# Value weights joined ahead of the mixtures, causal zeros by POOL selects, maxima from wide to narrow, turned queries in the ring of score banks

## The chip, the cores and the metric

One Trainium2 chip, all 8 cores. Each pair of cores gets one of four batches of 512 tokens, and every core holds all the weights and computes its whole batch alone; nothing is exchanged. The metric is the time of the slowest core on the device, in microseconds (us).

## The reference, cut to what matters

A stack of blocks on x of shape 512 x 128 (per core): half a block of causal attention with a mixture of 8 experts, a plain attention, the same half block again, a mixture of sparse attentions ("mosa"), four layers of an additive attention with MLPs, and the mixture of sparse attentions again.

```python
x = x + 0.5 * _L0_ffn_ref(_layernorm(x))   # causal attention, then 8 experts
x = x + _L0_attn_ref(_layernorm(x))        # plain attention
x = x + 0.5 * _L0_ffn_ref(_layernorm(x))   # the same weights again
x = x + 0.5 * _L1_ffn_ref(_layernorm(x))   # mosa
x = x + _L1_attn_ref(_layernorm(x))        # additive attention, depth 4
x = x + 0.5 * _L1_ffn_ref(_layernorm(x))   # mosa, the same weights again
...
scores = jnp.where(causal, scores, -1e9)                 # in _L0_ffn_ref: 16 heads of 8, 512 tokens
out = jnp.einsum('bhqk,bkhd->bqhd', softmax(scores), v)
...
AV = jnp.einsum('bekm,bemd->bekd', A, V)                 # in _L1_ffn_ref: V = Xg @ Wqkv[e][:, 2*HP:]
AV = AV * topk_vals[..., None]                           # 8 experts, 64 tokens each of 512
Xpre = jnp.einsum('bekj,eji->beki', AV, Wo)
```

## The kernel before, in words

The program is a sequence of parts, each with its own block of instructions for every engine, written in order by hand: `setup`, `attention` ("mla1", causal), `experts` ("moe1"), `attention` ("att", plain), `attention` ("mla2", causal), `experts` ("moe2"), `mosa` ("mosa1"), `additive`, `mosa` ("mosa2"). Between parts every engine waits until all five have left the one before (`enter`, `leave`). `keep_clock` (L133) issues matmuls on zeros whose results nobody reads, where TensorE would wait.

**Attention.** 16 heads are worked on as 8 pairs p; two pairs make a quad g. All five engines run one list of steps (`timed`, L458 to L475), each step with a due time in units of an eighth of a pair; the list is sorted by due time, and every engine issues the steps it takes part in, in that order. For pair p:
- `turn_max` (L781): TensorE turns queries and keys of the pair (8 transposes into bank 0), three ScalarE copies bring them to SBUF (L597, L603). This runs about two pairs ahead, and only for pairs up to 7, so that the last pairs have none.
- `max` (L807 on TensorE, L714 on VectorE): the scores of one head j and one tile t of 128 queries against the keys that they may see, 128 (t + 1) wide in a causal stage; VectorE adds the mask and takes the row maximum. Three banks (S1) in turn, four t by two j in a pair, t from 0 to 3.
- `max_rows` (L533 to L542): POOL splits the 8 columns of maxima in three bf16 parts and writes them in the query rows, so that the score matmul subtracts them.
- `turn_q` (L781): TensorE turns the queries with these parts, in bank 0 too; VectorE copies them out (L723).
- `score` (L827): rounds r = 0 to 5 of a causal pair. A round fills one of three banks (S2) with keys in rows and queries in columns: rounds 0 and 1 are key tile 0 (512 wide) of the two heads, rounds 2 and 3 are key tiles 1 and 3 (384 and 128), rounds 4 and 5 key tile 2 (256). After each block a matmul of an identity with a mask (L830) adds -1e30 to the 128 columns on the diagonal. ScalarE takes the exponential of the round (L614).
- `av` (L842): values times probabilities of four heads, per quad, in four parts by key tile, in the order 0, 1, 3, 2; then the output copy on ScalarE (L619, `av_out`), the turning back (L851, `o`) and the normalisation on VectorE (L729, L732).

At the end of a causal stage POOL forms the base of the residual, y (L551 to L557), after its last `max_rows`; VectorE adds the projection to it (L748).

**Experts.** TensorE begins a stage with 8 `keep_clock` matmuls (L1125) while the root mean squares are formed, then turns h and runs gates, `up` and `down`.

**Mosa.** Each expert has 64 chosen tokens; two experts share the partitions. After the softmax the probabilities are turned (L1608), the values are multiplied with them (L1618, `AVT`), copied by ScalarE and VectorE (L1369, L1475), multiplied with the output weights (L1629, `PRE`), scaled by the softmax's inverse sums (L1376 on ScalarE, L1479 on VectorE), and scattered to the tokens (L1639). In mosa1 some folding of later weights stands between (`fold_rows` on TensorE, L1843 and L1847; `fold_act_rows` on ScalarE, L1916 to L1918).

## Time and profile before

| | us |
|---|---|
| median of 3 runs | 472.38 |
| lowest and highest run | 459.59 and 492.42 |
| the profiled execution | 459.42 |
| its span (slowest core, from first to last instruction) | 457.6 |
| the first causal stage (mla1), its first exponential of scores starts at | 26.39 |
| the second (mla2), from its first exponential of scores to the sum of y | 197.36 to 243.30 |

The profiled execution is near the lowest run, and all times below are of it. The page lists busy time per engine over the whole span; the other views look at a stretch or at single instructions. A matmul's duration holds the time until its result has landed; the distance between two starts is what it costs the queue.

### The profile page before, as it was taken

How to read it: one execution, taken by the hardware profiler on the slowest of the kernel's cores; microseconds unless marked ns; L12 is line 12 of the kernel's file. 1: busy time of each engine (PE TensorE's matmuls, PEld its weight loads, DVE VectorE, ACT ScalarE, POOL GpSimd, SP SyncE). 2: the span in 40 equal slices, each digit the busy share in tenths (PEclk: the TensorE clock that was granted, in tenths of full speed). 3: DMA queues.
4: the chain of work that ended last, by engine and by line, in shares of the span. 5: the costliest groups of instructions: out<-in, count | busy, mean ns of one | idle time of the engine just before them, and what ended most of it. 6: DMA issues, size and time to landing. Idle time of an engine off the chain costs nothing.

```text
span 457.6 us, 9097 instructions; the slowest of 8 cores (453.4 to 457.6 us)
## 1 busy us (share of the span) xinstructions
PE 415.5 (91%) x3159; PEld 259.3 (57%) x3159; DVE 286.2 (63%) x1089; ACT 229.7 (50%) x504; POOL 121.6 (27%) x310
## 2 busy tenths in 40 slices
PE   7979888999899998979889999999899999897896
PEld 3545445677333323545445677776687878572275
DVE  5877634338988752967735337954758585838742
ACT  1677762425499865677763334334263636250121
POOL 4121151531011030121141003401535263546000
PEclk9999999999999999999999999999999999999899
DMA  5750000000000000000000870000000000000000
GB/s 111 178 174 2 3 1 0 1 1 2 0 2 0 2 1 1 0 2 2 1 2 4 246 181 35 0 3 1 2 2 0 1 2 0 2 0 1 0 3 24
DMA packets 13949, 11.40 MB, mean 25 GB/s; under 512 B 1288, under 2 KB 12880, under 8 KB 13904
## 3 DMA queue, kind: packets, MB, share of 16 engines
q1 hardware_dynamic: 13216, 10.50, 8.6%
q8 instruction: 25, 0.41, 0.4%
q10 hardware_dynamic: 688, 0.33, 0.3%
q14 instruction: 20, 0.16, 0.1%
HBM read 10.56 MB, written 0.26 MB: 24 GB/s over the span
## 4 chain that ended last, share of the span: by engine, by line
PE 58%; DVE 22%; issue 7%; ACT 6%; POOL 5%; DMA 1%; DVEq 0%; ACTq 0%; POOLq 0%
PE bank L1157 6%; PE bank L842 6%; PE bank L133 5%; PE bank L1142 5%; PE bank L781 3%; DVE masked L714 3%; PE bank L827 3%; PE bank L2420 3%; PE bank L2454 3%; DVE att_rowmax L717 3%; PE bank L807 3%; DVE mosa_work L1419 3%; DVE mosa_best L1417 2%; PE bank L2380 2%; PE bank L771 2%
## 5 line engine op out<-in xcount | busy, mean ns | idle before, releaser
L714 DVE CUSTOM_DVE_ANT_0 masked<-bank,mask_wide 128x128 bf16<-128x128 f32 (+3 forms) x128 | 57.4, 487 | 23.8 <-PE bank L807 23.0
L133 PE MATMUL bank<-blank 128*128 128x512 bf16 x245 | 64.9, 383 | 4.1 <-DVE mosa_work L1419 3.3
L614 ACT ACTIVATE mla_probs<-bank 128x512 f32<-128x512 f32 (+1 forms) x96 | 48.0, 531 | 24.6 <-PE bank L830 23.3
L717 DVE TENSOR_REDUCE att_rowmax<-bank 128x1 f32<-128x512 f32 x64 | 40.6, 682 | 8.1 <-PE bank L807 8.1
L614 ACT ACTIVATE att_probs<-bank 128x512 f32<-128x512 f32 x64 | 35.1, 616 | 11.2 <-PE bank L827 10.9
L133 PEld LDWEIGHTS bank<-blank 128*128 128x128 bf16 x245 | 22.4, 101 | 26.1 <-DVE mosa_work L1419 7.3
L807 PE MATMUL bank<-attn_kT,mla_qT_max 128*128 128x128 bf16 (+3 forms) x128 | 34.4, 301 | 2.3 <-DVE mla_rowmax L714 1.4
L1157 PEld LDWEIGHTS bank<-expert_w,moe_hidden 128*128 128x128 f32 x256 | 30.6, 192 | 7.8 <-issue 5.7
L827 PE MATMUL bank<-mla_qT,attn_kT 128*128 128x512 bf16 (+3 forms) x128 | 33.5, 300 | 0.0
L1038 ACT ACTIVATE moe_hidden<-bank 128x512 f32<-128x512 f32 x32 | 17.2, 597 | 30.0 <-PE bank L1142 29.9
L1095 DVE SCALAR_TENSOR_TENSOR y<-bank,moe_gates,y 128x128 f32<-128x128 f32 x48 | 13.5, 344 | 29.0 <-PE bank L1157 29.0
L1157 PE MATMUL bank<-expert_w,moe_hidden 128*128 128x128 f32 x256 | 31.0, 276 | 0.4 <-ACT moe_hidden L1038 0.4
L781 PE MATMUL bank<-identb,attn_q_parts 128*128 128x128 bf16 x192 | 18.8, 220 | 13.0 <-POOL attn_q_parts L542 9.9
L1142 PE MATMUL bank<-moe_hT,expert_w 128*128 128x512 f32 x64 | 29.9, 595 | 0.0
L781 PEld LDWEIGHTS bank<-identb,attn_q_parts 128*128 128x128 bf16 x192 | 12.1, 97 | 28.7 <-POOL attn_q_parts L542 19.4
L603 ACT COPY attn_kT<-bank 64x512 bf16<-64x512 bf16 x48 | 27.9, 580 | 0.3
L807 PE MATMUL bank<-attn_kT,att_qT_max 128*128 128x512 bf16 x64 | 23.7, 381 | 1.9 <-DVE att_rowmax L717 1.4
L827 PE MATMUL bank<-att_qT,attn_kT 128*128 128x512 bf16 x64 | 23.9, 383 | 1.1 <-ACT att_probs L614 0.8
L830 PE MATMUL bank<-mask_kq,identb 128*128 128x128 bf16 x128 | 24.5, 219 | 0.0
L533 POOL CAST mla_nm_hi<-mla_rowmax 128x8 bf16<-128x8 f32 x16 | 3.0, 189 | 80.0 <-DVE mla_rowmax L714 80.0
L842 PE MATMUL bank<-mla_probs,attn_v_ones 128*32 128x512 f32 (+3 forms) x256 | 21.8, 441 | 0.0
L827 PEld LDWEIGHTS bank<-mla_qT,attn_kT 128*128 128x128 bf16 x128 | 12.5, 98 | 9.4 <-issue 2.9
(406 smaller groups left out, 866.3 us busy)
## 6 DMA issues: line engine op xcount, KB each, us to landing
...
```

Of the source, the lines that this page charges most:

```text
L133: pe.matmul(bank[:, :], k.blank[:, 0:P], k.blank[:, :], start=True, stop=True)
L603: ins = act.copy(kT[own, p % KEY_BUFS, i - 1, :], TK[own, :])
L614: act.activation(probs[:, g % 2, 2 * (p % 2) + j, at[kt]:at[kt] + w], S2[n % 3][:, 0:w], ACT.Exp).then_inc(probs_sb.sem, 1)
L714: dve.tensor_tensor_reduce(k.masked[:, n % 4, 0:keys(t)], S1[n % 3][:, 0:keys(t)], k.mask_wide[:, N - keys(t):N], 1.0, NEG, ALU.add, ALU.m ...
L717: dve.tensor_reduce(row, S1[n % 3][:, 0:keys(t)], AX.X, ALU.max).then_inc(max_read.sem, 1)
L781: ins = pe.transpose(dst[:, P * t:P * t + P], parts[:, t, 2 * p:2 * p + 2, :].rearrange("p h s -> p (h s)"), k.identb[:, :])
L807: ins = pe.matmul(S1[n % 3][:, 0:keys(t)], qT_max[:, p % QUERY_BUFS, P * t:P * t + P], kT[:, p % KEY_BUFS, j, 0:keys(t)], start=True, stop ...
L827: ins = pe.matmul(out[:, col:col + w], kT[:, p % KEY_BUFS, j, P * kt:P * kt + P], qT[:, buf, p % 2, q_from(kt):N], start=True, stop=not ca ...
L830: ins = pe.matmul(out[:, col:col + P], k.identb[:, :], k.mask_kq[:, :], start=False, stop=True)
L842: ins = pe.matmul(AV[32 * j:32 * j + 32, q_from(kt):N], v_ones[:, kt, 4 * g + j, :], probs[:, g % 2, j, at[kt]:at[kt] + w], start=kt == ke ...
L1142: ins = pe.matmul(hid_bank(e, c)[:, :], w1[:, e, P * c:P * c + P], hT[:, :], start=True, stop=True)
L1157: ins = pe.matmul(dst, hidden[:, e % 2, c, P * t:P * t + P], w2[:, e, c, :], start=c == 0, stop=c == CH - 1)
```

## The change

- **Joined value weights.** In moe1 TensorE turns the value weights of the 8 mosa experts (`turn_values`), in moe2 it multiplies them with the output weights (`join_values`); ScalarE copies both out, the second over the value columns of `w_qkv`. Both stand where 8 `keep_clock` matmuls stood. In mosa the step `AVT` with its two copies goes, and `PRE` is now the probabilities times the joined values. In mosa1 `fold_rows` 3 comes after `PRE`, with one `keep_clock` and no longer three.
- **Causal zeros.** The mask matmuls (L830) go. After each exponential POOL sets what lies above the diagonal in the round's blocks to zero (`select_step`), and the value matmuls wait for that. Their due time is later by 0.7 (0.5 in the last quad).
- **Maxima wide to narrow.** In causal stages t runs from 3 to 0.
- **Row parts on POOL.** The first two parts are written straight to the query rows: four operations, not six. This holds in the plain attention too.
- **Turned queries.** In causal stages they no longer use bank 0 but take the next of the three S2 banks, as an entry between the score rounds, and each entry waits for the third one before it.

```diff
@@ attention
+        def max_tile(i):
+            return NT - 1 - i if causal else i
...
-            timed += [(first + 2 * t + j, ("max", p, t, j)) for t in range(NT) for j in range(2)]
+            timed += [(first + 2 * i + j, ("max", p, i, j)) for i in range(NT) for j in range(2)]
             timed += [(first + 7.1, ("max_rows", p)), (first + 10.9, ("turn_q", p)), (first + 11.9, ("turn_q_out", p))]
             timed += [(first + START + r * 8 / R, ("score", p, r)) for r in range(R)]
+            timed += [(first + START + (r + 1) * 8 / R, ("select", p, r)) for r in range(R)]
...
-            timed += [(e + (1.5 if final else 2.3), ("av", g, kt)) for e, kt in zip(ends, key_order)]
+            behind = 2.0 if final and causal else 1.5 if final else 3.0 if causal else 2.3
+            timed += [(e + behind, ("av", g, kt)) for e, kt in zip(ends, key_order)]
...
-        in_x = ("x_turned", "turn_max", "turn_q")
+        in_x = ("x_turned", "turn_max") if causal else ("x_turned", "turn_max", "turn_q")
+        in_s2 = [s for s in steps if s[0] == "score" or causal and s[0] == "turn_q"]
+        place_s2 = {s: i for i, s in enumerate(in_s2)}
...
+        def s2_bank(*step):
+            return S2[place_s2[step] % 3]
+
+        def wait_s2_free(eng, *step):
+            i = place_s2[step] - 3
+            if i < 0:
+                return
+            was = in_s2[i]
+            if was[0] == "turn_q":
+                eng.wait_ge(q_sb.sem, q_sb(0, was[1] + 1))
+            else:
+                eng.wait_ge(probs_sb.sem, probs_sb(0, R * was[1] + was[2] + 1))
...
-                    pool.tensor_copy(nm_hi[:, hs, :], rowmax[:, hs, :]).then_inc(max_part.sem, 1)
+                    pool.tensor_copy(rows(0), rowmax[:, hs, :]).then_inc(max_part.sem, 1)
...
+                def select_step(b, p, r):
+                    n, g = R * p + r, p // 2
+                    kts = [c[1] for c in rounds[r]]
+                    own = probs[:, g % 2, 2 * (p % 2) + rounds[r][0][0], :]
+                    blocks = own.rearrange("p (b c) -> p b c", c=P)
+                    first, last = at[kts[0]] // P, at[kts[-1]] // P
+                    own = blocks[:, first:last + 1:max(last - first, 1), :]
+                    pool.wait_ge(probs_sb.sem, probs_sb(b, n + 1))
+                    pool.affine_select(out=own, in_=own, compare_op=ALU.is_ge, fill=0.0, base=0,
+                                       pattern=[[0, len(kts)], [1, P]], channel_multiplier=-1).then_inc(causal_sb.sem, 1)
...
                 def score_step(b, p, r):
...
-                    if n >= 3:
-                        pe.wait_ge(probs_sb.sem, probs_sb(b, n - 2))
+                    wait_s2_free(pe, "score", p, r)
...
-                                        qT[:, buf, p % 2, q_from(kt):N], start=True, stop=not causal)
-                        if causal:
-                            ins = pe.matmul(out[:, col:col + P], k.identb[:, :], k.mask_kq[:, :],
-                                            start=False, stop=True)
+                                        qT[:, buf, p % 2, q_from(kt):N], start=True, stop=True)
...
-                    pe.wait_ge(probs_sb.sem, probs_sb(b, R * (2 * g + 1) + done + 1))
+                    ready = causal_sb if causal else probs_sb
+                    pe.wait_ge(ready.sem, ready(b, R * (2 * g + 1) + done + 1))
@@ experts
+def turn_values(pe, k, banks):
+    for g in range(2):
+        for i in range(VALUE_GROUP):
+            ins = pe.transpose(banks[g][:, D * i:D * i + D], k.w_qkv[:, VALUE_GROUP * g + i, 2 * D:3 * D], k.ident[:, :])
+        ins.then_inc(k.values_ps, 1)
+def join_values(pe, k, banks):
+    for g in range(2):
+        for i in range(VALUE_GROUP):
+            e = VALUE_GROUP * g + i
+            ins = pe.matmul(banks[g][:, D * i:D * i + D], k.w_vT[:, e, :], k.w_out[:, e, :], start=True, stop=True)
+        ins.then_inc(k.values_ps, 1)
+def copy_values(act, k, banks, base, dst):
+    for g in range(2):
+        act.wait_ge(k.values_ps, base + g + 1)
+        act.copy(dst[:, VALUE_GROUP * g:VALUE_GROUP * g + VALUE_GROUP, :],
+                 banks[g][:, :].rearrange("p (e d) -> p e d", d=D)).then_inc(k.values_sb, 1)
...
-                keep_clock(pe, k, bank[7], 8)
+                if name == "moe1":
+                    turn_values(pe, k, VALUES)
+                else:
+                    join_values(pe, k, VALUES)
@@ mosa
-                act.wait_ge(s_aps, 1)
-                act.copy(avT[:, 0, :, :].rearrange("p a d -> p (a d)"), AVT[0][:, 0:HN]).then_inc(s_asb, 1)
...
-                dve.wait_ge(s_aps, 2)
-                dve.tensor_copy(avT[:, 1, :, :].rearrange("p a d -> p (a d)"), AVT[1][:, 0:HN]).then_inc(s_asb, 1)
...
-                        ins = pe.matmul(AVT[e2][:, MK * i:MK * i + MK], v[rows, i, :], probsT[rows, i, :],
-                                        start=True, stop=True)
...
-                if make_rot:
-                    fold_rows(pe, k, SCORES[0], 3)
-                pe.wait_ge(s_asb, 2)
                 pe.wait_ge(s_scatter, PAIRS)
...
-                    ins = pe.matmul(PRE[h][half, at:at + D], avT[:, e % 2, i, :], w_out[:, e, :], start=True, stop=True)
+                    ins = pe.matmul(PRE[h][half, at:at + D], probsT[half, i, :], v[half, i, :], start=True, stop=True)
...
-                keep_clock(pe, k, AVT[0], 3)
+                if make_rot:
+                    fold_rows(pe, k, SCORES[0], 3)
+                    keep_clock(pe, k, bank[6], 1)
+                else:
+                    keep_clock(pe, k, bank[6], 3)
```

The order on TensorE in the first causal stage, before, from the maximum ahead of a turning of queries to the last scores of the pair in work (L807 are maxima, L781 turnings of queries `q_parts` and keys `k_parts`, L827 scores, L830 masks; bank4 to bank6 are the ring of scores):

```order
L807 MATMUL bank7<-attn_kT,mla1_qT_max 128x256 [waits mla1_max_read]
...
L781 MATMUL bank0<-identb,attn_q_parts 128x128 [waits mla1_k_sb,mla1_max_rows]
L781 MATMUL bank0<-identb,attn_q_parts 128x128 x3
L807 MATMUL bank1<-attn_kT,mla1_qT_max 128x256 [waits mla1_max_read]
L827 MATMUL bank5<-mla1_qT,attn_kT 128x256 [waits mla1_probs_sb]
L830 MATMUL bank5<-mask_kq,identb 128x128
L807 MATMUL bank2<-attn_kT,mla1_qT_max 128x384 [waits mla1_max_read]
L827 MATMUL bank6<-mla1_qT,attn_kT 128x256 [waits mla1_probs_sb]
L830 MATMUL bank6<-mask_kq,identb 128x128
L807 MATMUL bank7<-attn_kT,mla1_qT_max 128x384 [waits mla1_max_read]
```

The same stretch after (L838 are maxima, L812 turnings, L860 scores):

```order
L838 MATMUL bank2<-attn_kT,mla1_qT_max 128x512 [waits mla1_max_read]
L860 MATMUL bank6<-mla1_qT,attn_kT 128x384 [waits mla1_probs_sb]
L860 MATMUL bank6<-mla1_qT,attn_kT 128x128
L838 MATMUL bank7<-attn_kT,mla1_qT_max 128x384 [waits mla1_max_read]
L812 MATMUL bank4<-identb,attn_q_parts 128x128 [waits mla1_probs_sb,mla1_max_rows]
L812 MATMUL bank4<-identb,attn_q_parts 128x128 x3
L838 MATMUL bank1<-attn_kT,mla1_qT_max 128x384 [waits mla1_max_read]
L860 MATMUL bank5<-mla1_qT,attn_kT 128x256 [waits mla1_probs_sb]
...
L838 MATMUL bank2<-attn_kT,mla1_qT_max 128x256 [waits mla1_max_read]
L860 MATMUL bank6<-mla1_qT,attn_kT 128x256 [waits mla1_probs_sb]
```

The turned queries moved from bank0 to bank4, one of the ring; the score of 256 after them goes to bank5, which round 2 of the same pair had, and the next to bank6, which round 3 had. The maxima ahead of the turning are 512 and 384 wide instead of 256.

POOL in the first causal stage, before, from the last pair's row parts to the end:

```order
L533 CAST mla1_nm_hi<-mla1_rowmax 128x8 [waits mla1_max_read]
L535 TENSOR_TENSOR mla1_nm_rest<-mla1_rowmax,mla1_nm_hi 128x8 [waits mla1_max_part]
L537 COPY attn_q_parts<-mla1_nm_hi 128x2x4
L539 CAST mla1_nm_mid<-mla1_nm_rest 128x8 [waits mla1_max_part]
L541 TENSOR_TENSOR attn_q_parts<-mla1_nm_rest,mla1_nm_mid 128x2x4 [waits mla1_max_part]
L542 COPY attn_q_parts<-mla1_nm_mid 128x2x4
L551 TENSOR_SCALAR w_qkv_in<-w_qkv_in 128x128 [waits att_weights_in]
L553 TENSOR_TENSOR mla1_scale<-mla1_var,mla1_half2 128x4
L556 TENSOR_SCALAR y<-x,mla1_mv,mla1_scale 128x128 [waits mla1_scale_done]
L556 TENSOR_SCALAR y<-x,mla1_mv,mla1_scale 128x128 x3
```

And after:

```order
L557 TENSOR_TENSOR mla1_nm_rest<-mla1_rowmax,attn_q_parts 128x8 [waits mla1_max_part]
L559 CAST attn_q_parts<-mla1_nm_rest 128x2x4 [waits mla1_max_part]
L561 TENSOR_TENSOR attn_q_parts<-mla1_nm_rest,attn_q_parts 128x2x4 [waits mla1_max_part]
L572 AFFINE_SELECT mla1_probs<-mla1_probs 128x128 [waits mla1_probs_sb] x2
L572 AFFINE_SELECT mla1_probs<-mla1_probs 128x2x128 [waits mla1_probs_sb] x2
L572 AFFINE_SELECT mla1_probs<-mla1_probs 128x128 [waits mla1_probs_sb] x4
L572 AFFINE_SELECT mla1_probs<-mla1_probs 128x2x128 [waits mla1_probs_sb] x2
L572 AFFINE_SELECT mla1_probs<-mla1_probs 128x128 [waits mla1_probs_sb] x2
L582 TENSOR_SCALAR w_qkv_in<-w_qkv_in 128x128 [waits att_weights_in]
L584 TENSOR_TENSOR mla1_scale<-mla1_var,mla1_half2 128x4
L587 TENSOR_SCALAR y<-x,mla1_mv,mla1_scale 128x128 [waits mla1_scale_done]
```

Twelve selects (two pairs) now stand between the last row parts and the work on y.

## Rows read from the trace of the kernel before

**Rows 1.** The page: granted clock of TensorE in 40 slices, in tenths.
```profile
PEclk9999999999999999999999999999999999999899
```
**Rows 2.** Busy time of each engine in one stretch of the second causal stage.
```profile
core 7: us, PE busy (x) PEld busy (x) DVE busy (x) ACT busy (x) POOL busy (x), PEclk, DMA share, GB/s
206.85:218.44 11.59, 10.59 (x113) 6.11 (x116) 8.26 (x37) 9.25 (x20) 2.19 (x12) 1.00 0.01 2
```
**Rows 3.** Who waited for whom, 24 to 70 us (total, times, longest).
```profile
PE bank L781 <- POOL attn_q_parts L542: 4.9, 8, 1.1
```
**Rows 4.** Timeline, start and us: POOL and TensorE around one turning of queries.
```profile
28.09 0.19 POOL L533 CAST mla_nm_hi<-mla_rowmax 128x8 bf16<-128x8 f32 x1 [4.05 <-DVE mla_rowmax L714]
...
29.41 0.40 PE L781 MATMUL bank<-identb,attn_q_parts 128*128 128x128 bf16 x4 [1.15 <-POOL attn_q_parts L542]
29.64 0.27 PE L807 MATMUL bank<-attn_kT,mla_qT_max 128*128 128x256 bf16 x1
29.75 0.27 PE L827 MATMUL bank<-mla_qT,attn_kT 128*128 128x256 bf16 x1
29.86 0.22 PE L830 MATMUL bank<-mask_kq,identb 128*128 128x128 bf16 x1
29.92 0.33 PE L807 MATMUL bank<-attn_kT,mla_qT_max 128*128 128x384 bf16 x1
```
**Rows 5.** Timeline of ScalarE in the first causal stage.
```profile
26.39 0.60 ACT L614 ACTIVATE mla_probs<-bank 128x512 f32<-128x512 f32 x1 [2.47 <-PE bank L830]
...
27.35 0.62 ACT L614 ACTIVATE mla_probs<-bank 128x512 f32<-128x512 f32 x1
27.84 1.17 ACT L603 COPY attn_kT<-bank 64x512 bf16<-64x512 bf16 x2
29.04 1.79 ACT L614 ACTIVATE mla_probs<-bank 128x512 f32<-128x512 f32 x4
...
37.76 0.60 ACT L614 ACTIVATE mla_probs<-bank 128x512 f32<-128x512 f32 x1 [1.60 <-PE bank L830]
...
60.85 1.30 ACT L614 ACTIVATE mla_probs<-bank 128x512 f32<-128x512 f32 x2 [1.16 <-PE bank L830]
...
65.08 2.34 ACT L614 ACTIVATE mla_probs<-bank 128x256 f32<-128x256 f32 x5 [0.22 <-PE bank L830]
```
**Rows 6.** The chain that ended last: one block of outputs (384 and 128 wide).
```profile
35.89 1.00 PE bank L842 x16
```
**Rows 7.** Groups of POOL by line and form: busy us, mean ns, idle before.
```profile
L556 POOL TENSOR_SCALAR y<-x,mla_mv,mla_scale 128x128 f32<-128x128 f32 x8 | 6.3, 798 | 0.2
...
L553 POOL TENSOR_TENSOR mla_scale<-mla_var,mla_half 128x4 f32<-128x4 f32 x2 | 2.0, 1017 | 0.0
...
L274 POOL TENSOR_SCALAR_AFFINE_SELECT mask_wide<-mask_wide 128x128 f32<-128x128 f32 x1 | 0.3, 292 | 0.1
```
**Rows 8.** Timeline at the end of the second causal stage.
```profile
238.46 0.66 ACT L614 ACTIVATE mla_probs<-bank 128x256 f32<-128x256 f32 x2 [0.45 <-PE bank L830]
...
243.30 0.80 DVE L748 TENSOR_TENSOR y<-bank,y 128x256 f32<-128x256 f32 x2 [1.40 <-PE bank L880]
```
**Rows 9.** Timeline of the last steps of the two mixtures (mosa1, then mosa2).
```profile
314.75 1.11 PE L1618 MATMUL bank<-mosa_probsT,mosa_v 64*128 64x64 f32 x16
...
315.79 0.61 PE L1843 MATMUL bank<-add_q_side 128*128 128x2 f32 x4
...
316.88 1.09 PE L1629 MATMUL bank<-mosa_w_out,mosa_avT 128*64 128x128 f32 x16
316.99 0.17 ACT L1916 ACTIVATE add_rows<-bank 128x1 f32<-128x1 f32 x1 [0.75 <-PE bank L1847]
...
317.64 0.63 ACT L1376 ACTIVATE mosa_pre<-bank,mosa_inverse 128x128 f32<-128x128 f32 x2 [0.27 <-PE bank L1629]
...
318.75 1.49 PE L1639 MATMUL bank<-mosa_pre,mosa_scatter 128*128 128x128 f32 x11
...
447.06 1.11 PE L1618 MATMUL bank<-mosa_probsT,mosa_v 64*128 64x64 f32 x16
...
448.70 0.55 PE L1629 MATMUL bank<-mosa_w_out,mosa_avT 128*64 128x128 f32 x6 [0.52 <-DVE mosa_avT L1475]
```

78 lines of the change are left out of this document (39 added, 39 removed).

## The prediction

> **What bounds the kernel now.** I read the page first: the granted clock of TensorE is 9 tenths or more in every slice but one of the last [rows 1], so it runs at its 2.4 GHz level and the clock is no problem yet. Then the stretches of one causal stage. In 11.59 us, which is two head pairs at full load, the engines are busy for 10.59 (PE), 8.26 (DVE), 9.25 (ACT) and 2.19 us (POOL) [rows 2]: nobody is full, so a pair of 5.8 us is set by a chain of waits and not by an engine. The list of waits shows which: TensorE's turning of the queries (L781) waits 8 times for POOL, 4.9 us in one stage [rows 3]. TensorE works in order, so the maxima that stand behind that turning are late too, VectorE starves, and the next row maxima are late. The loop is: VectorE's last maximum, 1.3 us of POOL (28.09 to 29.41), TensorE, the copy on VectorE, two 384 and two 512 wide maxima on VectorE, POOL again [rows 4].
>
> The pulse of the stage is the start of each pair's first exponential: 26.39, 37.76 two pairs later, 60.85 after four more, and 65.35 for the eighth pair (the row at 65.08 begins with a short exponential of the pair before, some 0.27) [rows 5]. So pairs take 5.69, 5.77 and 4.50 on average: 38.96 us from the first to the last, 5.57 each. The second causal stage repeats this pattern.
>
> **Causal stages, the pairs.** Edits: eight masking matmuls per pair go from TensorE (each moves the queue on by 0.06, 29.86 to 29.92 [rows 4]: 0.48 us per pair, 7.7 in all); the maxima run from 512 wide to 128 wide; POOL's chain has four operations instead of six; the turned queries take an entry in the ring of three score banks. What each does to the loop:
> - With narrow maxima last, the work that TensorE has issued ahead of the turning is 512, 512 and 384 wide, and no longer 128, 128 and 256. VectorE chews on it while POOL works, so POOL's chain is hidden behind VectorE. Without that starving VectorE needs only its own work, 4.13 us per pair (8.26 by two [rows 2]), and the old loop no longer sets the pace.
> - What is late next is the ring. The entry for the turned queries stands between rounds 3 and 4. So round 4 now needs the exponential of round 2 to have been read out (before: round 1), and round 5 that of round 3. ScalarE has three copies in between. Counting from a pair's first score matmul: first exponential at 0.42 (0.38 of matmul and a semaphore), the second 0.96 later at 1.38, two copies from 1.87, the third exponential 1.20 later at 3.07, done at 3.67; the fourth starts at 3.56, done at 4.16 [rows 5]. So TensorE can issue round 4 at 3.7 and round 5 at 4.2; behind it stand a 256 wide maximum and round 5 itself (0.11 each) and eight turnings (0.23 per four [rows 4]), and the next pair's first score comes at 4.85.
> - Where the first part of a quad's outputs (512 wide, four matmuls) stands between rounds 4 and 5, add what such a block holds of the chain: 1.00 [rows 6], less the part of the wait for the fourth exponential that it covers: 3.7 + 0.11 + 1.0 + 0.22 + 0.46 = 5.5. In the pairs with the other parts and the output copy on ScalarE, the copy (0.47, as 0.96 less 0.49 [rows 5]) delays the fourth exponential and the blocks delay the second by about 0.25: 4.85 + 0.72 = 5.6.
> - The copies on ScalarE stand in the first five pairs only. The last two are free of them, and I give them VectorE's 4.15.
> Sum: 4.85 + 5.5 + 5.6 + 5.5 + 5.6 + 4.15 + 4.15 = 35.35, against 38.96: 3.6 less per stage, 7.2 for two. Bounds: from nothing (the ring's waits just replace POOL's) to ScalarE full, 4.3 us per full pair without and 4.75 with the output copy (the four exponentials of 0.49, two short ones of some 0.3, copies 0.47 + 1.20 [rows 5]): 22.4 for five pairs and 8.3 for the light two, 8.3 less per stage. I take 3.6, what the walk through the queues gives; it is also near the middle.
>
> **Start and end of the causal stages.** The first turning of the queries comes 0.3 us earlier (two of six operations fall out of a chain of 1.3), and the first scores no longer stand behind a turning that waited for the query copy because of a shared bank, some 0.4; I take 0.7 per stage, 1.4 together; bounds 0 and 2. At the end every output block waits for POOL's select. One select of 128x128 took 292 ns [rows 7]; with two semaphores that is 0.35, and 0.15 of it shows. More costly is what is queued behind the selects on POOL: the base of the residual (a power of 1.02 us, then four normalisations of 0.80 [rows 7]), which before ran at leisure and now begins after the last select. From the end of the last exponential (238.46 + 0.66 = 239.12) the sum that needs it started 4.18 us later, at 243.30 [rows 8]. Now POOL needs 0.35 + 1.02 + 3.15 + 0.2 = 4.7. So 0.5, and 0.15, is lost in the second stage, 0.2 more in the first, which has another scaling on POOL (wqkv) in front: +1.5 together. Bounds: 0.3 and 3.
>
> **The mixtures (mosa).** The value weights are joined with the output weights, so one step of products and its two copies fall out. In the second, the output step moves from 448.70 to 447.06, where the dropped step began: 1.64 less [rows 9]. In the first 316.88 - 314.75 = 2.1 would go, but the row folding (four small matmuls) now stands behind the output products, and ScalarE takes its three results before it scales its half. By the rows: products from 314.75 for 1.04 (until the folding's 315.79), the folding 1.09 (to 316.88), ScalarE's three results 0.38 (316.99 to 317.64, less the 0.27 idle), its scaling 0.63 [rows 9]; that ends at 317.9 or 318.0, where 318.75 stood: 0.8 less. Together -2.4; bounds -1.5 and -3.7. The price is paid in the expert stages: eight transposes, and later eight products, in place of eight keep-warm matmuls while TensorE waits there anyway, and two ScalarE copies, as wide as those of which two took 1.17 [rows 5], ahead of one that is on the path: +0.1; bounds 0 and 1.
>
> **The plain attention** has POOL's shorter chain too: 8 times 0.3 at most. It waits for POOL only in its first pairs: -0.4.
>
> **Sum.** -7.2 - 1.4 + 1.5 - 2.4 + 0.1 - 0.4 = -9.8. The profiled execution took 459.42 us for a span of 457.6; so 449.6. The median shown, 472.38, is over three runs from 459.59 to 492.42 and the profile lies at the lowest; I predict for such a run.
>
> **Rivals.**
> - The ring takes back all that the loop gives: pairs as before. For it speaks that round 4 would wait until 3.7 of a pair that takes some 5.7, and each semaphore I left out adds to it; against it, that the last two pairs have no copies. -9.8 + 7.2 = -2.6: 456.8.
> - ScalarE runs full: the bound above, 16.5 instead of 7.2: 440.3. For it speaks 9.25 busy of 11.59; against it the ring of three banks, of which the queries now hold one.
> - Slower: POOL becomes the bound. POOL needs 1.2 per pair for the row parts and then eight 128 wide blocks of select. At 292 ns a block it has 3.5, well under a pair. But L556, as wide and also float32, took 798 [rows 7]. At that price a pair costs POOL 7.6, 2.0 over the mean pair of before, on 14 pairs: +28, less the 2.6: 485. It decides from (5.57 - 1.2) / 8 = 0.55 us per block. The trace speaks for 0.29, but on idle neighbours: those selects ran at the start, and not beside VectorE's maxima.
> The Trainium skill (GPSIMD Engine Reference, Specifications) says that POOL's SBUF interfaces are shared with VectorE, with contention where VectorE uses both ports or reads two SBUF inputs. By that rule this rival would get its price; the masked maxima read one operand from SBUF and one from PSUM, so I see no more than a small chance for it.
> - TensorE's clock falls, now that it has less to do. Every slice shows the full level with 10.59 of 11.59 busy [rows 1, 2], and nothing lower to compare; a fall over the two stages would add TensorE's own work once more, about 4 us on each of 14 pairs, +50. Also a slower end.
>
> **Numbers.** Forecast 0.45; ring 0.26; ScalarE full 0.20; POOL the bound 0.06; clock 0.03. The 80% range goes from 442 to 459. "2%" (about what a measurement can tell from no change here) is 9.2 us, under 450.2. My forecast sits on that edge: six tenths of it and all of the ScalarE case are faster, with 0.01 of the ring case: 0.48. Slower 0.09. Same 0.43.
>
> **What would show it.** Right: first exponentials 4.8 to 5.6 apart at full load, about 4.2 in the last two pairs; TensorE's longest waits inside a pair in front of rounds 4 and 5, on ScalarE; no starving of VectorE after the turned queries; selects near 0.3 and 0.4 us; the y sum in both causal ends waiting for POOL. Wrong: TensorE still waiting a microsecond for POOL in front of the turning; selects over 0.5 us; a granted clock under 1 in the causal stages; pairs at 5.5 or more throughout, which would be the ring.

## The result and the profile after

The changed kernel's profiled execution took 454.73 us (span 452.9) where the one before took 459.42 (span 457.6): 4.7 us less, the forecast was 9.8 less. The ratio of the times is 0.9896, 95% interval 0.9867 to 0.9924: 1.0% faster, and the whole interval is within 2%. In some executions a die runs at a lower clock and takes longer; ratios leave these out, and lengths and spans are read on cores whose clock was undisturbed over what is read.

Since that is little, I read lengths of stages. From the first projection of the second causal stage to the first up product of the expert stage behind it, before and after (timelines of TensorE):

```profile
182.83 1.99 PE L771 MATMUL bank<-w_mla,mla_xT 128*128 128x256 f32 x8 [0.30 <-ACT mla_xT L574]
...
248.67 3.68 PE L1142 MATMUL bank<-moe_hT,expert_w 128*128 128x512 f32 x8
```

```profile
181.15 1.99 PE L802 MATMUL bank<-w_mla,mla_xT 128*128 128x256 f32 x8 [0.30 <-ACT mla_xT L605]
...
245.41 5.38 PE L1209 MATMUL bank<-moe_hT,expert_w 128*128 128x512 f32 x8
```

That is 65.84 and 64.26 us. The eight cores of one execution agree on this length within 0.06 us, so it tells edits apart that the whole time cannot; I call it **the stage length** below. The second row of each has a second finding: the same eight products took 3.68 us before and 5.38 now.

The page after: POOL's slices, and the granted clock, which now has a second 8 (slice 22, the start of that expert stage; compare [rows 1]). The stretch below it is on the slow products of core 1: there the granted clock was at half, the 1.2 GHz level.

```profile
POOL 3144464621011020144563003501545353637000
PEclk9999999999999999999998999999999999999899
...
core 1: us, PE busy (x) PEld busy (x) DVE busy (x) ACT busy (x) POOL busy (x), PEclk, DMA share, GB/s
246.20:249.40 3.20, 3.20 (x5) 1.28 (x4) 2.22 (x19) 2.41 (x4) 0.00 (x0) 0.50 0.19 18
```

The price can be read within this one execution. From the first up product to the end of the expert stage (the first instruction of mosa1 on TensorE) the five cores with 5.38 took 31.72 us and the three with 3.68 took 30.51, as all eight did before: 1.21 us.

Two pairs at full load of the second causal stage (the answer to [rows 2]), and the list of waits from 182 to 246 us (total, times, longest):

```profile
core 1: us, PE busy (x) PEld busy (x) DVE busy (x) ACT busy (x) POOL busy (x), PEclk, DMA share, GB/s
205.97:217.51 11.54, 9.77 (x97) 5.07 (x100) 8.32 (x36) 9.31 (x19) 5.38 (x20) 1.00 0.00 1
```

```profile
PE bank L860 <- ACT mla_probs L645: 3.0, 6, 0.8
PE bank L812 <- POOL attn_q_parts L561: 2.8, 5, 0.7
```

TensorE has 0.8 us less to do in two pairs, POOL 3.2 more, and the two pairs take 11.54 us instead of 11.59: nearly all that TensorE was relieved of has become waiting. The wait for POOL's row parts was 4.5 us in this stage before (4.9 in the first, [rows 3]) and is 2.8 now, and a wait for the exponentials has appeared, 3.0.

ScalarE in the first causal stage, the answer to [rows 5]:

```profile
26.33 0.60 ACT L645 ACTIVATE mla_probs<-bank 128x512 f32<-128x512 f32 x1 [1.65 <-PE bank L860]
...
31.20 0.60 ACT L645 ACTIVATE mla_probs<-bank 128x512 f32<-128x512 f32 x1 [0.39 <-PE bank L860]
...
36.91 0.60 ACT L645 ACTIVATE mla_probs<-bank 128x512 f32<-128x512 f32 x1 [0.39 <-PE bank L860]
...
62.58 2.39 ACT L645 ACTIVATE mla_probs<-bank 128x256 f32<-128x256 f32 x5 [0.16 <-PE bank L860]
```

The pulse is 4.87 us for the first pair, 5.71 for the second, and the eighth starts at 62.91 (62.58 and a short exponential): 36.58 us for seven pairs, before 38.97. In the second stage the pairs start at 195.39, 200.26, 205.97, 211.81, 217.51, 222.90, 227.71 and 231.97, so the seven take 4.87, 5.71, 5.84, 5.70, 5.39, 4.81 and 4.26: 36.58, where they took 38.60 before (197.36 to 235.95).

One pair with a 512 wide output block, on TensorE and then on ScalarE:

```profile
213.81 0.40 PE L812 MATMUL bank<-identb,attn_q_parts 128*128 128x128 bf16 x4 [0.69 <-POOL attn_q_parts L561]
214.05 0.33 PE L838 MATMUL bank<-attn_kT,mla_qT_max 128*128 128x384 bf16 x1
215.10 0.28 PE L860 MATMUL bank<-mla_qT,attn_kT 128*128 128x256 bf16 x1 [0.73 <-ACT mla_probs L645]
215.31 1.07 PE L873 MATMUL bank<-mla_probs,attn_v_ones 128*32 128x512 f32 x8
216.31 0.28 PE L838 MATMUL bank<-attn_kT,mla_qT_max 128*128 128x256 bf16 x1
216.43 0.27 PE L860 MATMUL bank<-mla_qT,attn_kT 128*128 128x256 bf16 x1
```

```profile
216.74 0.39 ACT L645 ACTIVATE mla_probs<-bank 128x256 f32<-128x256 f32 x1 [0.93 <-PE bank L860]
217.51 0.60 ACT L645 ACTIVATE mla_probs<-bank 128x512 f32<-128x512 f32 x1 [0.39 <-PE bank L860]
218.01 0.58 ACT L628 COPY mla_qT_max<-bank 128x512 bf16<-128x512 bf16 x1
218.95 0.60 ACT L645 ACTIVATE mla_probs<-bank 128x512 f32<-128x512 f32 x1 [0.36 <-PE bank L860]
```

TensorE waits 0.69 us for POOL, 0.73 ahead of round 4 (215.10), and only then comes the output block, which holds round 5 back to 216.43; so ScalarE idles 0.93. The next pair's second exponential (218.95) waits again, behind the next block.

Selects on POOL, by form (busy us, mean ns), and the end of the second stage (to [rows 8]):

```profile
L572 POOL TENSOR_SCALAR_AFFINE_SELECT mla_probs<-mla_probs 128x128 f32<-128x128 f32 x64 | 18.1, 292 | 9.2 <-ACT mla_probs L645 8.5
L572 POOL TENSOR_SCALAR_AFFINE_SELECT mla_probs<-mla_probs 128x256 f32<-128x256 f32 x32 | 12.8, 407 | 11.0 <-ACT mla_probs L645 10.4
```

```profile
234.79 0.66 ACT L645 ACTIVATE mla_probs<-bank 128x256 f32<-128x256 f32 x2 [0.75 <-PE bank L860]
...
236.90 3.14 POOL L587 TENSOR_SCALAR y<-x,mla_mv,mla_scale 128x128 f32<-128x128 f32 x4
...
240.07 0.76 DVE L779 TENSOR_TENSOR y<-bank,y 128x256 f32<-128x256 f32 x2 [1.71 <-POOL y L587]
```

The sum waits for POOL, 4.62 us behind the end of the last exponential (235.45). And the mixtures, to [rows 9]:

```profile
312.66 1.09 PE L1682 MATMUL bank<-mosa_v,mosa_probsT 64*64 64x128 f32 x16
...
315.84 3.84 PE L1696 MATMUL bank<-mosa_pre,mosa_scatter 128*128 128x128 f32 x32 [0.79 <-ACT mosa_pre L1441]
...
444.04 1.09 PE L1682 MATMUL bank<-mosa_v,mosa_probsT 64*64 64x128 f32 x16
...
445.91 0.38 PE L1696 MATMUL bank<-mosa_pre,mosa_scatter 128*128 128x128 f32 x1
```

From the dropped step's place to the scatter it was 4.00 us in the first and is 3.18: 0.82 less. In the second the dropped step began at 447.06 ([rows 9]) and the products begin at 444.04, 3.02 us ahead; the scatter begins at 450.58 before and 445.91 now, 4.67 ahead: 1.65 less.

### The profile page after: what moved, and what is told of

Its sections match the earlier page's. It is cut to its first block, busy times and chain, and to the rows that moved or that the text cites. A ratio compares the mean times of both kernels' runs of the same rounds, so it can differ in the third digit from the quotient of the medians.

```text
span 452.9 us, 8808 instructions; the slowest of 8 cores (448.2 to 452.9 us)
## 1 busy us (share of the span) xinstructions
PE 408.3 (90%) x3005; PEld 250.2 (55%) x3005; DVE 286.0 (63%) x1087; ACT 230.4 (51%) x506; POOL 144.9 (32%) x356
## 4 chain that ended last, share of the span: by engine, by line
PE 58%; DVE 19%; ACT 12%; issue 4%; POOL 4%; DMA 1%; POOLq 1%; DVEq 0%; ACTq 0%
PE bank L873 7%; PE bank L1224 6%; PE bank L1209 6%; PE bank L133 5%; PE bank L860 4%; ACT mla_probs L645 4%; PE bank L2477 3%; PE bank L2511 3%; DVE att_rowmax L748 3%; PE bank L838 3%; DVE mosa_work L1484 3%; ACT attn_kT L634 3%; DVE mosa_best L1482 2%; PE bank L812 2%; DVE masked L745 2%
## 5 line engine op out<-in xcount | busy, mean ns | idle before, releaser
L745 DVE CUSTOM_DVE_ANT_0 masked<-bank,mask_wide 128x512 bf16<-128x512 f32 (+3 forms) x128 | 57.4, 488 | 18.5 <-PE bank L838 17.1
L133 PE MATMUL bank<-blank 128*128 128x512 bf16 x227 | 60.8, 383 | 4.1 <-DVE mosa_work L1484 3.3
L645 ACT ACTIVATE mla_probs<-bank 128x512 f32<-128x512 f32 (+1 forms) x96 | 47.0, 530 | 19.7 <-PE bank L860 18.8
L838 PE MATMUL bank<-attn_kT,mla_qT_max 128*128 128x512 bf16 (+3 forms) x128 | 35.5, 302 | 2.2 <-DVE mla_rowmax L745 1.3
L860 PE MATMUL bank<-mla_qT,attn_kT 128*128 128x512 bf16 (+3 forms) x128 | 31.6, 301 | 6.4 <-ACT mla_probs L645 5.9
L572 POOL TENSOR_SCALAR_AFFINE_SELECT mla_probs<-mla_probs 128x128 f32<-128x128 f32 (+1 forms) x96 | 30.2, 330 | 20.2 <-ACT mla_probs L645 18.8
L133 PEld LDWEIGHTS bank<-blank 128*128 128x128 bf16 x227 | 20.7, 101 | 24.5 <-DVE mosa_work L1484 7.3
L1209 PE MATMUL bank<-moe_hT,expert_w 128*128 128x512 f32 x64 | 31.6, 624 | 0.0
L838 PE MATMUL bank<-attn_kT,att_qT_max 128*128 128x512 bf16 x64 | 23.7, 381 | 1.9 <-DVE att_rowmax L748 1.6
L860 PE MATMUL bank<-att_qT,attn_kT 128*128 128x512 bf16 x64 | 23.9, 383 | 1.1 <-ACT att_probs L645 0.8
L812 PE MATMUL bank<-identb,attn_q_parts 128*128 128x128 bf16 x192 | 18.7, 220 | 6.7 <-POOL attn_q_parts L561 5.5
L838 PEld LDWEIGHTS bank<-attn_kT,mla_qT_max 128*128 128x128 bf16 x128 | 12.1, 97 | 18.0 <-issue 8.7
L860 PEld LDWEIGHTS bank<-mla_qT,attn_kT 128*128 128x128 bf16 x128 | 11.6, 97 | 18.5 <-ACT mla_probs L645 13.5
L812 PEld LDWEIGHTS bank<-identb,attn_q_parts 128*128 128x128 bf16 x192 | 13.1, 98 | 15.8 <-POOL attn_q_parts L561 10.7
```

Of the source, the lines that this page charges most:

```text
L133: pe.matmul(bank[:, :], k.blank[:, 0:P], k.blank[:, :], start=True, stop=True)
L572: pool.affine_select(out=own, in_=own, compare_op=ALU.is_ge, fill=0.0, base=0, pattern=[[0, len(kts)], [1, P]], channel_multiplier=-1).the ...
L645: act.activation(probs[:, g % 2, 2 * (p % 2) + j, at[kt]:at[kt] + w], s2_bank("score", p, r)[:, 0:w], ACT.Exp).then_inc(probs_sb.sem, 1)
L745: dve.tensor_tensor_reduce(k.masked[:, n % 4, 0:keys(t)], S1[n % 3][:, 0:keys(t)], k.mask_wide[:, N - keys(t):N], 1.0, NEG, ALU.add, ALU.m ...
L812: ins = pe.transpose(dst[:, P * t:P * t + P], parts[:, t, 2 * p:2 * p + 2, :].rearrange("p h s -> p (h s)"), k.identb[:, :])
L838: ins = pe.matmul(S1[n % 3][:, 0:keys(t)], qT_max[:, p % QUERY_BUFS, P * t:P * t + P], kT[:, p % KEY_BUFS, j, 0:keys(t)], start=True, stop ...
```

## The experiments

Lengths in one table: the first causal stage (on cores that began their projections before 9.0 us), the second one, the mean span of all core executions with a mean granted clock of 0.98 and up, the ratio with its interval where there is one, and on how many of these cores in the profiled execution the granted clock fell at the start of the first and of the second expert stage, with a loss of over 0.8 us.

| kernel | first | second | mean span | ratio | clock falls |
|---|---|---|---|---|---|
| before | 67.43 | 65.84 | 454.6 to 455.4 | 1 | 0/8, 0/8 |
| changed | 65.31 | 64.25 | 450.7 | 0.9896 | 1/8, 5/8 |
| e1 keep-warm | 65.57 | 65.30 | 451.1 | | 0/4, 0/4 |
| e2 join alone | 67.41 | 65.84 | 453.9 | | 5/6, 0/6 |
| e3 attention alone | 65.32 | 64.26 | 452.5 | | 0/8, 4/8 |
| e4 queries in bank 0 | | 65.05 | 452.6 | | |
| e5 wide last | 67.66 | 66.60 | 455.4 | 1.0015 [0.9994, 1.0036] | 0/6, 0/6 |
| e6 selects alone | 69.75 | 67.12 | 458.1 | 1.006 [1.0031, 1.0089] | 1/8, 0/8 |
| e7 base early | 64.88 | 64.05 | 449.2 | | 2/6, 0/6 |
| e8 masks on PE | 64.82 | 63.62 | 448.7 | | 0/4, 0/4 |
| e9 block ahead | 63.64 | 62.58 | 447.6 | 0.9857 [0.9821, 0.9894] | 5/8, 1/8 |
| e10 blocks apart | 63.17 | 62.12 | 446.4 | 0.9828 [0.9789, 0.9868] | 4/8, 3/8 |
| e11 last block later | 62.84 | 62.00 | 445.0 | 0.9784 [0.9755, 0.9814] | 2/6, 0/6 |
| e12 selects twice | 67.85 | 66.6 to 67.6 | 455.4 | 1.0022 [1.0006, 1.0038] | 4/8, 1/8 |
| e13 masks, blocks moved | 63.85 | 62.65 | 446.4 | 0.9837 [0.9801, 0.9873] | 5/8, 0/8 |
| e14 all moved | 62.38 | 61.56 | 443.1 | 0.9763 [0.9730, 0.9797] | 2/8, 0/8 |
| e15 all moved, warm | 62.37 | 61.57 | 442.9 | 0.9742 [0.9661, 0.9823] | 1/8, 0/8 |

Where the cores of a run differ, the first two columns have the shortest. The granted clock also fell inside causal stages. In e6's second stage three cores at 1.00 have 67.12; on the other five it fell (0.79 on average from 229 to 237 us) and they have 68.7. In e12's, three cores have 66.6 and the five on which it fell 67.0 to 67.6. In the first stage it fell on all eight cores of e6, on all those of e12 that the column counts, and on four of six in e5 (not on those shown). So the 69.75 of e6 and the 67.85 of e12 each hold such a fall.

**e1: keep-warm matmuls back at the expert stages.**

```diff
                     join_values(pe, k, VALUES)
+                keep_clock(pe, k, bank[5], 8)
```

> The changed kernel with eight 512-wide keep-warm matmuls put behind the joining products of the second expert stage (those that the change replaced). Theory (TensorE's clock): the first eight up products of that stage take 3.68 us again on every core, with a granted clock of 1.00, in place of 5.38 us at 0.86; the stage is 1.4 us shorter and the kernel 1.4 us faster than the changed kernel, ratio to before 0.987. Rival (the joining products and the ScalarE copies behind them hold the stage up by themselves, or the drop at this place is chance): the eight products stay at 5.38 us on several cores and the ratio stays at 0.9896.

TensorE of one core (core 1):

```profile
242.68 1.89 PE L133 MATMUL bank<-blank 128*128 128x512 bf16 x8
...
246.27 3.68 PE L1210 MATMUL bank<-moe_hT,expert_w 128*128 128x512 f32 x8
```

The products are back at 3.68 us on all four undisturbed cores. That does not show that the keep-warm matmuls did it: e7, e11 and e14 below have none there and no fall in the second expert stage either (0/6, 0/6, 0/8). The price I did not expect: the eight themselves take 1.7 us (242.68 to 244.41), 0.7 of it fits into waits, and the first up product comes 1.05 us later. The edit also puts eight into the first expert stage, where they cost 0.26 us. Gain and price cancel (mean span 451.1 against 450.7).

**e2 and e3: the two halves of the change.** In e2 the attention is that of before with the joined weights; in e3 the functions `experts` and `mosa` are those of before, all else changed.

> The kernel before with the joined value weights alone (expert stages and mixtures of the changed kernel, attention as before). Theory: the mixtures give 2.5 us, the clock at the start of the second expert stage takes 1.4 back, so 1.1 us faster, ratio 0.9975. Rival (the clock drop belongs to the changed end of the attention stage, with its longer wait of TensorE, and not to the join): no drop here, 2.5 us faster, ratio 0.9945.

> The changed kernel with the expert stages and mixtures of before (no joined weights, keep-warm matmuls back): the attention edits alone. Theory: 1.65, 0.2 and 1.6 us gained in the three attention stages and no clock drop, so 3.5 us faster than before, ratio 0.9925, which is more than the attention edits keep in the whole change if the join starts the drop. Rival (the drop comes with the later end of the attention stage): the first up products of the second expert stage take 5.4 us here too and only 2.1 us is left, ratio 0.9955.

e2: mean span 1.3 us under before, nearly my 1.1, but by another way: no fall in the second expert stage, and one in the first, where the transposes stand, on five cores of six. e3: mean span 2.7 us under before, stages as in the whole change, and in the second expert stage a fall on four cores of eight, though all eight keep-warm matmuls are there:

```profile
244.83 5.38 PE L1201 MATMUL bank<-moe_hT,expert_w 128*128 128x512 f32 x8
```

So the rival is right about e3: the fall does not need the join, and my reading that the join "replaced the keep-warm" fell.

**e4, e5, e6: what the three attention edits are worth apart.**

```diff
-        in_x = ("x_turned", "turn_max") if causal else ("x_turned", "turn_max", "turn_q")
+        in_x = ("x_turned", "turn_max", "turn_q")
-        in_s2 = [s for s in steps if s[0] == "score" or causal and s[0] == "turn_q"]
+        in_s2 = [s for s in steps if s[0] == "score"]
...
-            return s2_bank("turn_q", p)[:, 0:256].bitcast(BF16) if causal else XQ
+            return XQ
...
-                    if causal:
-                        wait_s2_free(pe, "turn_q", p)
-                    else:
-                        wait_x_free(pe, x_was)
+                    wait_x_free(pe, x_was)
```

This is e4. e5 is one line, and e6 is both:

```diff
         def max_tile(i):
-            return NT - 1 - i if causal else i
+            return i
```

> The changed kernel with the turned queries back in bank 0, which they share with the turning for the maxima, so that the three score banks hold scores alone. Theory (the ring sets the pace of the changed loop, as the prediction walked it): rounds 4 and 5 wait for one exponential earlier, pairs get shorter by up to 0.4 us, 2 to 4 us less in the two causal stages; but the sharing of bank 0 with the turning for the maxima comes back at the start of a stage (0.2 us each). Ratio to before 0.982 to 0.986. Rival (the chain of ScalarE's exponentials, POOL's selects and the output blocks sets the pace, or the shared bank does): pairs stay at 5.7 us and the ratio within 0.002 of 0.9896, or above it.

> The changed kernel with the maxima narrow to wide again (the 512 wide ones last), all else as changed. All figures are for the second causal stage from its projections to the first up product, which took 65.84 us before and 64.25 in the changed kernel. Theory (the order of the maxima is what hides POOL's chain of row parts): VectorE starves again in front of the turned queries, 0.3 to 0.4 us per pair come back, 66.5 to 67 us. Rival (the order is worth nothing, since the pace is set by exponentials, selects and output blocks): 64.0 to 64.5 us.

> The changed kernel with narrow-to-wide maxima and the turned queries in bank 0: of the attention edits only the selects on POOL, the shorter chain of row parts and the later output blocks are left. Second causal stage, 65.84 before and 64.25 changed. Theory (the three edits help only together; freed TensorE time is idle time under the old loop, and the end pays for POOL): 65.5 to 66.5 us, as before. Rival (taking the masks off TensorE is the whole gain): 64.0 to 64.5 us.

e4: 65.05 (six cores at a granted clock of 1.00 in this stage), so the ring entry gives 0.8 us. But it does not give it in the pairs. ScalarE's first exponential in e4:

```profile
208.93 0.60 ACT L645 ACTIVATE mla_probs<-bank 128x512 f32<-128x512 f32 x1 [2.56 <-PE bank L857]
```

That is 15.15 us behind the first projection of the stage (193.78), where it is 14.24 in the changed kernel (181.15 to 195.39): 0.91 later. The seven pairs then take 36.47 us, and 36.58 in the changed kernel. The entry is worth 0.9 at the start of the stage and costs 0.1 in the pairs. TensorE's wait for the exponentials goes, as the theory wanted, but this comes for it (e4, waits of TensorE, 194 to 249 us):

```profile
PE bank L812 <- ACT attn_kT L634: 4.7, 4, 1.4
```

The turning for the maxima and that of the queries follow each other in bank 0, and ScalarE's three copies have to empty it in between. e5: 66.60, so the order of the maxima gives 2.35 us: 2.7 in the seven pairs (39.31 in e5), less 0.4 at the start, which is 13.86 us in e5. TensorE's wait for POOL is back (e5, 183 to 238 us; 2.8 us and five times in the changed kernel):

```profile
PE bank L812 <- POOL attn_q_parts L561: 5.7, 7, 1.0
```

e6: 67.12, 1.3 us worse than before, more than I had allowed: with the old order and the old bank, the selects and the later blocks are a loss by themselves, 0.65 in the seven pairs (39.25) and 0.7 behind them.

**e7: the base of the residual early on POOL.** In the timed list, with the power and one normalisation per step:

```diff
+            timed += [(first + 7.2, ("base", p // 2))] if p % 2 else []
```

> The changed kernel with the base of the residual (power and four normalisations on POOL) moved from behind the last select to behind the row parts of pairs 1, 3, 5 and 7. Theory (the end of a causal stage waits for POOL): the last sum starts 0.8 to 1.0 us earlier behind the last exponential, each causal stage is 0.6 to 1.0 us shorter (second one 63.3 to 63.65), ratio to before 0.986. Rival (TensorE's transposes and output products end as late as POOL there, or the selects that now come behind a normalisation hold output blocks up): not more than 0.2 us per stage.

0.20 us in the second stage, 0.43 in the first: POOL's tail was on the path, but with little behind it. The first sum in y now waits for TensorE's projection and starts 3.19 us behind the start of the output copies instead of 3.50:

```profile
239.25 0.80 DVE L781 TENSOR_TENSOR y<-bank,y 128x256 f32<-128x256 f32 x2 [1.40 <-PE bank L913]
```

**e8: masks on TensorE again, no selects.**

```diff
-                                        qT[:, buf, p % 2, q_from(kt):N], start=True, stop=True)
+                                        qT[:, buf, p % 2, q_from(kt):N], start=True, stop=not causal)
+                        if causal:
+                            ins = pe.matmul(out[:, col:col + P], k.identb[:, :], k.mask_kq[:, :],
+                                            start=False, stop=True)
...
-                ready = causal_sb if causal else probs_sb
+                ready = probs_sb
...
-            behind = 2.0 if final and causal else 1.5 if final else 3.0 if causal else 2.3
+            behind = 1.5 if final else 2.3
```

> The changed kernel with the causal masks added by TensorE's masking matmuls again and no selects on POOL; wide-to-narrow maxima and the queries' entry in the ring of score banks stay. Second causal stage, 64.25 in the changed kernel. Theory (in the new loop TensorE's own queue is on the path, and its eight masking matmuls cost 0.48 us a pair; the end gains 0.9): 64.25 + 3.4 - 0.9, some 66.5 us. Rival (the output blocks that wait for exponential and select are the path, so the select costs as much as the masks did): 63.5 to 64.5 us.

63.62 us: the rival. With eight more matmuls per pair the stage is 0.63 us shorter. That stands at the end: 0.3 up to the last exponential and 0.4 behind it, where nothing waits for selects. The seven pairs take 36.6 us, as with selects (36.58). The order of TensorE around the block (core 5) tells why they are no longer:

```profile
212.24 1.06 PE L880 MATMUL bank<-mla_probs,attn_v_ones 128*32 128x512 f32 x8
213.24 0.40 PE L816 MATMUL bank<-identb,attn_q_parts 128*128 128x128 bf16 x4
213.47 0.33 PE L842 MATMUL bank<-attn_kT,mla_qT_max 128*128 128x384 bf16 x1
213.91 0.28 PE L864 MATMUL bank<-mla_qT,attn_kT 128*128 128x256 bf16 x1
```

Here the block stands ahead of the turning and fills the wait for POOL. The change's later due times (3.0 for 2.3), which the selects call for, had taken it out of there and put it in front of round 5.

**e9, e10, e11: the output blocks at other places.** The due time of a block is the end of its last round plus `behind`; e9 has the first of these conditions, e10 the first and second, e11 the first and third.

```diff
-            timed += [(e + behind, ("av", g, kt)) for e, kt in zip(ends, key_order)]
+            timed += [(e + (2.6 if causal and not final and kt == 0 else
+                            4.1 if causal and not final and kt != 2 else
+                            4.2 if causal and final and kt == 0 else behind), ("av", g, kt))
+                      for e, kt in zip(ends, key_order)]
```

> The changed kernel with the 512 wide output block of the first three quads put between the turning of the next queries and score round 4 (it stood between rounds 4 and 5). All figures are for the second causal stage, 64.25 us in the changed kernel. Theory (where the loop loses is the place of this block: TensorE waits 0.73 us for an exponential ahead of round 4, and then the block keeps round 5 and its exponential 0.93 us late): the block fills the wait, 0.7 us less in each of three odd pairs, 62.0 to 62.6 us. Rival (VectorE's chain of maxima sets the pace in those pairs, and the block delays them wherever it stands): 63.8 to 64.3 us.

> As the run with the first block ahead of round 4, and the 384 and 128 wide blocks also moved, from between score rounds 0 and 1 of the next pair to behind round 1. Theory (each block between two score rounds delays ScalarE, here 0.36 us ahead of the second exponential): 0.3 us less in each of three pairs, some 0.9 us less than with the first block alone. Rival (ScalarE has copies to do and the delay is made good later): within 0.2 us of the run with the first block alone.

> As the run with the first block ahead of round 4, and the 512 wide block of the last quad put behind score round 5 (it stood ahead of round 4, where TensorE waits 0.45 us for POOL's select and the last two exponentials wait 0.75 us for TensorE). Theory: the last exponential ends 0.7 to 1.0 us earlier, but TensorE still has its three blocks of 2.4 us to do, so the stage is 0.3 to 0.5 us shorter than with the first block alone. Rival (the blocks are the path, not the exponentials): no gain, or 0.3 us lost.

TensorE in e9 (core 1), the same place as in the changed kernel above:

```profile
208.08 0.40 PE L812 MATMUL bank<-identb,attn_q_parts 128*128 128x128 bf16 x4 [0.69 <-POOL attn_q_parts L561]
208.32 0.33 PE L838 MATMUL bank<-attn_kT,mla_qT_max 128*128 128x384 bf16 x1
208.57 1.07 PE L873 MATMUL bank<-mla_probs,attn_v_ones 128*32 128x512 f32 x8
209.57 0.28 PE L860 MATMUL bank<-mla_qT,attn_kT 128*128 128x256 bf16 x1
209.69 0.27 PE L838 MATMUL bank<-attn_kT,mla_qT_max 128*128 128x256 bf16 x1
209.86 0.28 PE L860 MATMUL bank<-mla_qT,attn_kT 128*128 128x256 bf16 x1
```

The wait of 0.73 is filled, and round 5 follows round 4 by 0.29 us instead of 1.33. The stage is 1.67 us shorter: 0.83 each in the second and fourth pair (4.88 for 5.71), and nothing in the sixth (4.81 in both), which has no copies for the maxima on ScalarE and so no wait in front of round 4 to fill. e10 takes 0.46 more where I expected 0.9, between theory and rival. e11 takes 0.58 off e9, a little over the theory: the last exponential ends 0.85 earlier. In e11 the sum in y no longer waits for POOL:

```profile
231.74 0.80 DVE L779 TENSOR_TENSOR y<-bank,y 128x256 f32<-128x256 f32 x2 [1.40 <-PE bank L911]
```

**e12: every select twice**, the first time into a spare tile.

```diff
+                    if n >= 4:
+                        pool.wait_ge(causal_sb.sem, causal_sb(b, n - 3))
+                    pool.affine_select(out=spare[:, n % 4, 0:len(kts), :], in_=own, compare_op=ALU.is_ge,
+                                       fill=0.0, base=0, pattern=[[0, len(kts)], [1, P]], channel_multiplier=-1)
                     pool.affine_select(out=own, in_=own, compare_op=ALU.is_ge, fill=0.0, base=0,
```

> The changed kernel with every select on POOL done twice, the first time into a spare tile that nobody reads. A block's select costs POOL 0.29 or 0.41 us, so a pair costs it 1.2 + 2 x 2.0 = 5.2 us of 5.2 to 5.8. Theory (POOL has room, but its queue is in order, so the row parts start later behind selects and each output block waits one select longer): 0.3 to 0.5 us per pair, second causal stage 66.5 to 68 us in place of 64.25. Rival (POOL's selects are hidden at twice their price too): at most 64.9 us.

The length fits the theory, its reason doesn't: full pairs still take 5.71 and 5.83 us, with POOL busy 9.43 of 12. Of the 2.3 us on cores whose clock held, 0.4 is in the sixth pair (5.19 for 4.81); the rest stands at the end, where the last quad's first block waits (0.45 us in the changed kernel):

```profile
240.11 1.06 PE L878 MATMUL bank<-mla_probs,attn_v_ones 128*32 128x512 f32 x8 [1.96 <-POOL mla_probs L577]
```

**e13, e14, e15: all together.** e14 is the changed kernel with e7's step and all three conditions above; e13 is e8 with every output block at the place that it has in e14; e15 is e14 with two keep-warm matmuls where e1 has eight.

> Masks on TensorE and no selects, with the output blocks at the places of the best run so far (the 512 wide one ahead of round 4, the next behind round 1 of the next pair, the last quad's behind round 5). Second causal stage; the same places with selects gave 62.0 us, masks with the old places 63.62. Theory (TensorE's queue is the path once the blocks fill its waits, so now the masks cost what was forecast, 0.48 us a pair, less what the end gains): 63.4 to 65 us. Rival (TensorE's freed time is worth nothing at any place of the blocks): 61.4 to 62.3 us.

> The changed kernel with the three output blocks moved and the base of the residual early on POOL. Second causal stage: 62.0 us with the blocks alone. Theory (the two add up; the base alone gave 0.20 in this stage and 0.43 in the first): 61.6 to 61.8 us, ratio to before 0.977. Rival (now that the last blocks end earlier, POOL's base alone would be late, so more is gained): 61.0 to 61.5 us.

> As the run with all moved, and two 512 wide keep-warm matmuls behind the joining transposes and products of both expert stages. Theory (two of them fit into the 0.3 us that TensorE waits there for VectorE and keep the clock up): no core loses the 0.9 to 1.2 us at the start of an expert stage, and the stages are not more than 0.2 us longer; ratio 0.001 to 0.002 below the run without them. Rival (two are too few, or the fall comes from what went before the join): cores with 30.5 to 30.7 us (first expert stage) or 67.2 us (second) are as many as without.

e14's stage (core 4):

```profile
178.01 1.99 PE L804 MATMUL bank<-w_mla,mla_xT 128*128 128x256 f32 x8 [0.30 <-ACT mla_xT L607]
...
239.57 3.68 PE L1211 MATMUL bank<-moe_hT,expert_w 128*128 128x512 f32 x8
```

61.56 us, and the kernel 2.4% faster than before, over twice the change's own gain. Its expectation, and e13's, took the 62.0 of e11 for all three blocks, but e11 has only two of them moved: with e10's 0.46 for the third, 61.54 would come without the early base. So the base gives nothing here, as e11's row above shows too, and that 61.56 came out beside the theory's 61.6 is luck. e13 has 62.65, between the two forecasts: with the blocks in the waits the selects are worth 1.09 us a stage, 0.98 of it in the seven pairs (35.45 and 34.47), where the 0.48 per pair would be 3.4. e15 is no longer than e14, so two keep-warm matmuls are free; one core of eight fell instead of two, which settles nothing, and its ratio does not differ from e14's.

## Why the prediction was wrong

| term | forecast | measured |
|---|---|---|
| pairs, two stages | -7.2 | -4.4 (2.4 and 2.0) |
| start of the stages | -1.4 | -0.5 |
| end of the stages | +1.5 | +1.7 (1.0 and 0.7) |
| mixtures | -2.4 | -2.5 |
| expert stages | +0.1 | +1.2 |
| plain attention | -0.4 | -0.2 |
| sum | -9.8 | -4.7 |

**Pairs: the step that failed.** The forecast's largest term, 3.6 us a stage, was 2.4 and 2.0. The narrow maxima did what it said: 2.7 us in the pairs of one stage by e5. The walk to round 4 held to the tenth: from a pair's first score matmul to round 4 it is 3.71 us (forecast 3.7), and the first pair took 4.87 (4.85). The rival that has the ring take all back fell, as the pairs did get shorter; yet the ring is not what makes them so, as e4's pairs without the entry are 0.1 us shorter in sum. What failed is the walk behind round 4 and the price of the last two pairs. For the pair with the 512 wide block the walk gave 5.5, and 5.71 came: a second maximum of 0.11 and 0.1 us ahead of the block were left out. For the pair with the copy it gave 5.6, and 5.84 and 5.39 came. The last two, "free of them, and I give them VectorE's 4.15", took 4.81 and 4.26: the sixth pair has the third quad's 512 wide block, 1.0 us of TensorE's queue, and the seventh an output copy on ScalarE (230.12) and the other blocks. In sum the seven pairs are 36.58 where 35.35 was forecast, 1.2 us a stage, of which the last two pairs are 0.8. A further 0.4 is that the second stage did not repeat the first: before, its seven pairs took 38.60 us and not 38.97.

The forecast lists the masks' 0.48 us per pair, 7.7 in all, first among its edits. Its sum did not use them, and rightly: its own walk has TensorE waiting at round 4. e8 shows them worth nothing in the pairs as the change has them, e13 some 1.1 us a stage once the blocks fill the waits, e9 that the place of one block per quad is worth more (1.67). That place, which the selects' later due times set, has no term in the forecast but the 1.00 of the block.

**Start.** A step here failed too. From the first projection to the first exponential the second stage took 14.53 us before, 14.44 in e6 (the shorter chain alone), 13.86 in e5 (the ring entry too) and 14.24 in the changed kernel. So the shared bank gave 0.6 and the chain 0.1, together the forecast's 0.7; the wide maxima first, which had no price at this place, took 0.4 back. In the changed kernel the row parts are ready 0.06 us ahead of the end of four keep-warm matmuls in front of the turning, and the copy of the turned queries on VectorE stands behind two 384 wide maxima, the second of which TensorE issued right after the turning. In the first stage the slowest cores gained 0.2 us, those whose inputs land early 0.7.

**End.** Mechanism and price held: the sum waits for POOL (1.71 us idle), 4.62 us behind the last exponential where 4.7 was said. Not in the forecast was that the last two exponentials wait 0.75 us for TensorE behind a block that waits for its select, 0.3 us more from the eighth pair's first exponential to the last one's end. e7 prices the base at 0.20 and 0.43 us in the changed kernel; with the blocks moved (e14) it is worth nothing.

**Mixtures.** Right, -0.82 and -1.65 against -0.8 and -1.64.

**Expert stages.** The joined weights themselves cost nothing where the clock holds: without them (e3) the stage lengths are the same, and on the three cores without a fall the rest of the expert stage is as long as before (30.51 us). The clock had no price in this term: 1.2 us on the slowest core (the products 1.7 longer, part of it hidden). That it is the clock shows in the changed kernel itself, by cores with and without the fall, with the same program ahead. The forecast's rival of a falling clock, 0.03, was about the causal stages, where it did not fall in the changed kernel. With this term at the forecast's 0.1 the kernel would have been 5.8 us faster: of the 4.0 still missing the pairs are 2.8 and the start 0.9.

**POOL as the bound.** Fell: 292 and 407 ns, and in e12 still 297 and 411 with POOL doing twice the work. The Trainium skill (GPSIMD Engine Reference, Specifications) has POOL contend with VectorE where that uses both ports or reads two SBUF inputs. The masked maxima read one; their 512 wide ones took 689 ns after and 686 before. By that rule these maxima do not contend with POOL, and the trace agrees.

**What stays open:** why the clock falls at some expert stages and on some cores only. It fell in e2 without the attention edits (first expert stage), in e3 with all keep-warm matmuls in place (second expert stage), and at no expert stage of e5 or e8; in e5, e6 and e12 it fell inside causal stages instead. No run shows what sets it off, and none shows that keep-warm matmuls prevent it.
